# Bias products over 128 rows, one merged load step, and a new order of steps on every engine, in a three-part pipelined transformer kernel

**Profile.** The page is one execution under the profiler, slowest core; times in us unless marked ns, Lnnn a source line. Parts: engine busy times, 40 slices in busy tenths (PEclk is TensorE's granted clock), DMA queues, the critical chain, the costliest instruction groups (busy, mean ns, idle before and its releaser), DMA issues.

```text
span 1819.1 us, 32943 instructions
## 1 busy us (share of the span) xinstructions
...
## 2 busy tenths in 40 slices
...
DMA packets 40357, 28.19 MB, mean 15 GB/s; under 512 B 19826, under 2 KB 38274, under 8 KB 40196
## 3 DMA queue, kind: packets, MB, share of 16 engines
...
## 4 chain that ended last, share of the span: by engine, by line
PE 71%; ACT 10%; DVE 10%; issue 6%; SPq 2%; POOL 1%; DMA 0%; POOLq 0%; DVEq 0%; ACTq 0%
PE bank L736 13%; PE bank L674 13%; PE bank L702 7%; PE bank L813 6%; PE bank L628 5%; PE bank L630 5%; PE bank L629 5%; ACT a_prob L989 5%; PE bank L828 3%; PE bank L715 3%; PE bank L658 2%; DVE a_sum L1258 2%; DVE a_xn L1185 2%; PE bank L728 2%; SPq L454 2%
## 5 line engine op out<-in xcount | busy, mean ns | idle before, releaser
L1598 POOL TENSOR_TENSOR resid<-xres,a_c 128x256 f32<-128x256 f32 x32 | 23.2, 726 | 337.8 <-DVE x L1359 337.7
L1618 POOL TENSOR_TENSOR y<-y,u 128x512 f32<-128x512 f32 x128 | 162.9, 1272 | 39.1 <-DVE u L1351 34.0
L1610 POOL TENSOR_TENSOR u<-xe,Ef 128x512 f32<-128x512 f32 x96 | 130.2, 1370 | 35.1 <-ACT Ef L1086 35.1
L674 PEld LDWEIGHTS bank<-a_xnT,a_wq 128*128 128x128 f32 x1024 | 125.3, 193 | 17.2 <-issue 14.1
L813 PE MATMUL bank<-u,Gm 128*128 128x512 f32 x256 | 130.7, 614 | 4.5 <-DVE Gm L1343 3.8
L628 PE MATMUL bank<-w_e_hi,cT_hi 128*128 128x512 f32 x256 | 120.8, 472 | 10.2 <-DVE c_c L1407 10.2
L736 PEld LDWEIGHTS bank<-a_wo,a_prob 128*128 128x128 f32 x512 | 95.7, 192 | 48.9 <-ACT a_prob L989 36.9
L736 PE MATMUL bank<-a_wo,a_prob 128*128 128x256 f32 x512 | 119.6, 387 | 10.5 <-ACT a_prob L989 10.5
L674 PE MATMUL bank<-a_xnT,a_wq 128*128 128x128 f32 x1024 | 126.0, 277 | 0.0
L1579 POOL TENSOR_TENSOR a_prob<-a_prob,a_mask 128x1024 f32<-128x1024 f32 x32 | 75.6, 2361 | 104.9 <-DVE a_prob L1229 104.9
L674 PE MATMUL bank<-c_xnT,c_wq 128*128 128x128 f32 x1024 | 124.5, 280 | 0.0
...
## 6 DMA issues: line engine op xcount, KB each, us to landing
...
```

The source lines that it names most:

```text
L674: mm = pe.matmul(bank(f"q{half}")[:, m * P:(m + 1) * P], X.wq[:, k, hp * P:(hp + 1) * P], X.xnT[:, k, :], start=k == 0, stop=k == KD - 1)
L1610: pool.tensor_tensor(u[l][:, :], xi[:, :], (E0u if l == 0 else Ef[l])[:, :], ALU.mult)\
L1618: pool.tensor_tensor(y[:, :], y[:, :], tm[l][:, :], ALU.add).then_inc(g.done(f"y{l}"), 1)
```

**Old kernel.**

- median of 3 runs: 1818.32 us (1817.47 to 1819.48)
- the profiled execution's own time: 1821.07 us
- span of its profile: 1819.1 us
- busy PE, PEld, DVE, ACT, POOL: 90%, 70%, 63%, 50%, 47%
- mean granted TensorE clock: 0.97
- time from one tile to the next in the middle: 51.5 us

**Computes.**

```python
a = cond(x, bias, mask)                 # 16-head attention with one k/v head, causal, layernorm after
x = x + liquid(a)                       # rms norm, gated scan with decay: the residual inside is a
#   x_in = silu(xn @ W1); z = xn @ W2
#   a_mod = sigmoid(x_in @ A_proj_w + A_proj_b)      <- the decay bias
#   h = a_mod * a_base * h + B * x_in ; y = (h . C + D * x_in) * silu(z)
c = cond2(x)                            # the same attention with l2-normed q and k, relative position bias
x = x + moe(c)                          # argmax gate over 8 experts
#   y_all = einsum('td,edh->eth', c, expert_w) + expert_b   <- the expert bias
#   out = einsum('te,eth->th', onehot, y_all)
```

**Change tried.** It has three parts.

1. The tiles of the bias products get 128 rows instead of 33 and 40; the new rows hold zeros (the low parts stay in rows 32 and up), and what fills, casts and copies these tiles covers 128 partitions. What is computed is the same.
2. On SP, `position_bias` follows the load of the expert weights ahead of iteration 3 instead of standing ahead of iteration 4.
3. `ORDER` and `TURNS` are written anew for all engines. Much of it is a rotation: the loop now begins at another place of the cycle, so that many lags grow by one, and the set-up between iterations 1 and 2 falls between other steps. Within the cycle, steps move too.

```diff
 ORDER = {
     "pe": """
-        c.ex3@5 a.kv@1 c.PT0@4 c.PT1@4 b.m2@3 c.O@4 b.m3@3 a.q0@1 b.xt@2 c.W@4 c.eb@5 b.x@2 b.yT@3
+        c.oT@5 a.O@2 b.E0@3 b.G@3 b.E1@3 b.E2@3 a.xt@1 a.W@2 b.E3@3 b.m0@3 b.m1@3 c.ex2@5 a.kv@1 c.PT0@4
...
     "sp": """
-        c.mask@4 a.mask@1 b.xres@3 a.x@1 c.store@5""",
+        a.mask@1 b.xres@2 a.x@0 c.store@5 c.mask@2""",
...
-        a_bias_parts = sb("decay_bias", [33, 2, D + NST], F32R)
-        bias_ones = sb("bias_ones", [33, P], F32R)
+        a_bias_parts = sb("decay_bias", [P, 2, D + NST], F32R)
+        bias_ones = sb("bias_ones", [P, P], F32R)
...
-        a_bias = y[0:33, :]
-        ones_f = yn[0:33, 0:P]
-        zeros_f = yn[0:33, P:P + 2 * NST]
+        a_bias = y[:, :]
+        ones_f = yn[:, 0:P]
+        zeros_f = yn[:, P:P + 2 * NST]
...
-        b_e = sb("b_e", [LVW + NE, D])
-        b_e_parts = sb("b_e_parts", [LVW + NE, D], F32R)
+        b_e = sb("b_e", [P, D])
+        b_e_parts = sb("b_e_parts", [P, D], F32R)
...
-        ohT = sb("ohT", [LVW + NE, P], F32R)
+        ohT = sb("ohT", [P, P], F32R)
...
-            iterations(sp, "sp", steps, before={0: load_weights, 3: load_experts, 4: position_bias})
+            def load_rest():
+                load_experts()
+                position_bias()
+
+            iterations(sp, "sp", steps, before={0: load_weights, 3: load_rest})
...
-                    act.copy(ohT[:, :], banks["c.oT"][0:LVW + NE, 0:P]).then_inc(a.done("oT"), 1)
+                    act.copy(ohT[:, :], banks["c.oT"][:, 0:P]).then_inc(a.done("oT"), 1)
```

More of the change, by code:

```diff
@@ L107 @@
     "pe": """
-        c.ex3@5 a.kv@1 c.PT0@4 c.PT1@4 b.m2@3 c.O@4 b.m3@3 a.q0@1 b.xt@2 c.W@4 c.eb@5 b.x@2 b.yT@3
-        c.ct@4 b.z@2 c.lg@4 b.out@3 c.oT@4 c.ex0@4 a.q1@1 a.S0@1 a.S1@1 c.xt@3 b.xiT@2 c.kv@3 c.q0@3
-        c.q1@3 b.a0@2 c.kT@3 b.a1@2 c.qs@3 c.ex1@4 c.qt@3 c.S0@3 c.S1@3 a.PT0@1 a.xt@0 a.PT1@1
-        b.gt@2 b.E0@2 b.E1@2 a.O@1 b.E2@2 b.E3@2 c.ex2@4 b.G@2 a.W@1 b.m0@2 b.m1@2""",
+        c.oT@5 a.O@2 b.E0@3 b.G@3 b.E1@3 b.E2@3 a.xt@1 a.W@2 b.E3@3 b.m0@3 b.m1@3 c.ex2@5 a.kv@1 c.PT0@4
@@ L112 @@
+        c.PT1@4 b.m2@3 c.O@4 b.m3@3 a.q0@1 c.ex3@5 b.xt@2 c.W@4 c.eb@5 b.x@2 b.yT@3 c.ct@4 b.z@2 c.lg@4
+        c.ex0@4 b.out@3 a.q1@1 a.S0@1 c.xt@3 a.S1@1 b.xiT@2 c.kv@3 c.q0@3 c.q1@3 c.kT@3 b.a0@2 b.a1@2 c.qs@3
+        c.S0@3 c.qt@3 c.S1@3 b.gt@2 a.PT0@1 a.PT1@1 c.ex1@4""",
     "act": """
-        a.rstd2@2 c.PT0@4 c.PT1@4 b.rms@2 c.O0@4 c.O1@4 b.xnT@2 c.rstd2@4 c.cT@4 b.yT@3 a.q0@1
-        b.xe@2 b.ze@2 c.le@4 b.xs@2 b.zs@2 a.q1@1 c.rstd@3 a.rstd@0 c.xnT@3 b.xiT@2 c.ksq@3 c.kr@3
-        c.q0@3 c.oT@4 a.expm@1 c.q1@3 a.prob@1 b.ae0@2 b.ae1@2 b.nl@2 c.qr@3 a.PT0@1 a.xnT@0 a.PT1@1
@@ L116 @@
-        b.BT@2 b.E0@2 b.E0u@2 a.O0@1 a.O1@1 c.expm@3 b.E1@2 b.E2@2 c.prob@3 b.E3@2""",
+        b.ae0@3 b.ae1@3 c.qr@4 b.nl@3 a.PT0@2 a.PT1@2 b.BT@3 c.oT@5 a.O0@2 a.O1@2 b.E0@3 b.E0u@3 b.E2@3
+        b.E1@3 c.expm@4 a.xnT@1 c.prob@4 b.E3@3 a.rstd2@2 c.PT0@4 c.PT1@4 b.rms@2 c.O0@4 c.O1@4 a.q0@1
+        b.xnT@2 c.rstd2@4 c.cT@4 a.rstd@0 b.yT@3 c.le@4 b.xe@2 b.ze@2 b.xs@2 c.rstd@3 a.q1@1 c.xnT@3 b.xiT@2
+        c.ksq@3 b.zs@2 c.kr@3 a.expm@1 c.q0@3 c.q1@3 a.prob@1""",
     "dve": """
-        c.ac6@5 c.ac7@5 a.c@2 b.t1@3 b.t2@3 b.xn@2 b.t3@3 b.yl@2 a.K@1 a.V@1 c.st2@4 c.out@5 c.c@4
@@ L119 @@
[L119 to L122, removed]
+        c.ac3@5 c.den@4 a.st2@2 b.t0@3 a.c@2 c.ac4@5 c.ac5@5 b.t1@3 b.t2@3 b.xn@2 b.t3@3 c.ac6@5 a.st@0
+        b.yl@2 c.ac7@5 c.st2@4 c.out@5 c.c@4 c.cl@4 c.lg@4 a.K@1 c.oh@4 a.V@1 b.xg@2 c.ac0@4 b.zg@2 b.x1@3
```

30 lines of the change are left out of this document (15 added, 15 removed).

**Outcome.** Run time went down by 1.7%.

The changed kernel takes 1790.26 us (median of 4 runs, 1787.79 to 1791.58) against 1818.9 for the kernel before: a ratio of 0.9833, interval 0.9805 to 0.9862. That is about 29 us less where 49 were forecast. The profiled execution took 1791.45 us with a span of 1789.7 at a granted clock of 0.97.

What follows compares the result with a forecast made beforehand. The prediction took PE to bound the kernel in the middle; its terms, -22.3 + 8.7 - 39.3 + 10.2 - 3 - 3.5 = -49.2 us, took 1818.32 to 1769 us, range 1752 to 1798.

Steps and rivals of the forecast that it cites:

- Part 1: Bias products `b.a0`, `b.a1`, `c.eb` on PE: 128 rows save 0.77 us a tile, 22.3 us in 29 tiles.
- Rival 1: Gaps around the bias products come from something other than their shape, so the rows buy nothing: 1791 us; chance 0.06.
- Part 3a: PE's new order adds three tile-shape changes, at `c.xt` and `c.qt`, 0.10 us each: 8.7 us more in 29 tiles.
- Part 3b: PE's wait for `qss` ahead of `c.qt` goes entirely, as `c.qs` moves right behind `a.den` on DVE: 39.3 us less.
- Part 3c: PE's waits at `a.W`, `c.xt`, `c.ct` and `b.E0` may grow: 0.35 us a tile, 10.2 us more.
- b.E0: PE's step that needs `b.nh`, which now meets GpSimd's `c.addb`: wait grows 0.2 us a tile, range 0 to 0.5.
- rival 2: The stall travels: `b.nh` and `a.xn` lose to GpSimd, PE waits at `b.E0`, `a.xt` or `a.W`: 1798 to 1813; chance 0.10.
- Rival 3: Softmax of `c` comes late for `c.PT0`: PE waits 2.7 us a tile, 78 us more, 1847; chance 0.06.
- Start: Tile 0 and set-up: set-up ends 12.7 us earlier, 10 us of hidden work comes behind it: 3 us less.
- Part 2: `position_bias` passes three DMA issues of tile 2 on its way ahead: 0 us.
- End: Last tile: `c.ex0` ahead of `c.oT` and four banks for the `c.ex` steps remove waits: 3.5 us less.

Runs made afterwards that it cites:

- e_xt: The changed kernel with `c.xt` on PE moved from between `a.S0` and `a.S1` to behind them: 1787.13 us, ratio 0.9822 to the kernel before.
- e_axn_e3: The changed kernel with DVE's `a.xn` moved behind `c.cl` and ACT's `b.E3` moved ahead of `c.prob`: 1816.71 us, ratio 0.9976 to the kernel before.

**Why the prediction was right in sign and too large.**

The direction and the range held; of the 49 us, 29 came. That the time fell inside the range is in part luck, since two errors go against each other. The sum had PE's repeated waits 1.00 us a tile shorter (1.35 less, 0.35 more); they are 0.08 longer. It had PE's own stream 0.47 shorter (0.77 less, 0.30 more); it is 0.91 shorter. The first error is 1.08 a tile too much, the second 0.44 too little, and 0.64 over 28 tiles is 18 of the 20 us that are missing. Term by term:

- **Part 1, the rows (-22.3).** The mechanism was right, and so was the products' own price (0.77 counted; 0.87 measured in the steps of the rows-alone kernel). The step that failed is "I count 29 tiles, those in which PE is the bound": within each of these tiles there were places where PE was not. Two chains of fixed length stood in the stream. `c.ct` took back 0.22, which the prediction had at 0.05; and, in the old order, the wait for `qss` 0.20. Measured: 0.47 a tile in the old order, 0.68 in the new and 0.68 where no repeated wait is left (12.3, 19.1 and 22.4 us of span). Rival 1 is refuted.
- **Part 3a, shape changes (+8.7).** The price was about right: taking the two at `c.xt` away saved the products 0.23, 0.12 for each where the sum has 0.10. What failed is that only the added changes were counted: the new order alone leaves PE's stream 0.15 a tile shorter, not 0.30 longer. Which products give the rest was not taken apart, and for the change at `c.qt` there is no experiment. In the time the saving of `e_xt` doesn't show, since `c.kv` waited for `c.xnT` instead.
- **Part 3b, `qss` (-39.3).** The wait went, as said, by the steps said (`qss` at 934.16, behind `a_rden`). What failed is "I take the whole wait off": taken away alone in the old order it was worth 1.00 a tile of its 1.30 (27.7 us of span); in the new order other waits took its place, next item.
- **Part 3c, waits that may grow (+10.2).** Here lies most of the error. `b.E0` and `c.xt` needed nothing, and `a.W` even lost its 0.24. But `a.xt`, in the sum at nothing and named only in rival 2, waits 1.14 a tile. Rival 2 was right for `a.xn` and wrong for `b.nh`, which won. Its price of 1 to 1.5 us was right too, its chance of 0.10 too low: the prediction's own rule said that the stall travels with `a.xn`, and the new neighbours of `a.xn` could be read from the order. The time that it gave, 1798 to 1813, did not come, because the other terms of 3c were nothing and PE's stream gained more than counted.
- **Rival 3, `c.norm` late.** True in kind, small in size: 0.48 a tile. The lock that it put on `a.xn` also held `b.ag` ahead of `c.S0`, `c.mk`, the second half of `c.mx` and `c.sub`.
- **Start (-3): -0.2** up to the first `c.q0`. The set-up ended 10.9 us earlier (97.40 against 108.34 for the first product behind it), not 12.7; and what came behind it, from `a.O` to the end of `a.W`, took 10.8 (97.40 to 108.18), not 10: `a.W` of tile 0 lasted 6.09 us, nearly all of it at a granted clock of 0.50, where it had lasted 5.13 and the clock rose to 1.00 during it.
- **Part 2: 0**, shown. **End (-3.5):** behind the last of the 28 periods 6.1 us are gained, some of it still the saving of the tiles that follow there; no wait for `c.ex3` is left. Not taken apart further.

Why did removing 1.14 us of waits change nothing? The period of the changed kernel is that of a loop through GpSimd: `c.qs`, `b.BC`, `b.ag`, `c.S0`, `c.S1`, `c.addb`, `c.addm`, `c.mx`, `c.sub`, `c.prob`, `c.den`, `c.norm`, `c.PT0`, and from there PE back to `c.qs`. The wait in front of `a.xt` lay beside the GpSimd part of it. Taking only the first away left 50.63 (in both ACT orders, in the tiles without a lost race), taking only the block of `c.sub` away 50.45, taking both away 49.84: this is shown by the four runs. That `b.ag`, blocked beside `a.norm`, lengthens the loop is read from the chain alone; no run moves it. Races on top of that are not in any table: in `e_axn_e3` tiles with a lost one took 1.2 us more, and 2.8 where the clock fell too.

The Trainium skill (SBUF — State Buffer, Who interferes with whom) says which operations of VectorE contend with GpSimd: `tensor_scalar` can, where its operands allow a two-port mode, and one with two SBUF inputs does; reductions and those with a single SBUF input outside the two-port modes don't. The traces agree in each case above: the `tensor_scalar` steps `c.mk`, `a.xn`, `b.ag` (2.37, 2.30, 1.71 us) and `c.sub` with its two inputs (2.27) against the reduction and `c.ac2` (1.21, 0.47).
